# A graph layer on eight cores: GpSimd's large work to VectorE, contiguous transfers, plain float32 messages, new orders

**Trace summary.** One profiled execution on the slowest core, in us unless ns is written; L12 is line 12 of the kernel. 1 busy time (PEld: TensorE's weight loads), 2 busy tenths in 40 slices (PEclk: granted clock), 3 DMA queues, 4 the chain that ended last, 5 costly groups with the idle time before them and its releaser, 6 DMA issues.

```text
span 87.9 us, 1692 instructions; the slowest of 8 cores (84.2 to 87.9 us)
## 1 busy us (share of the span) xinstructions
PE 65.5 (75%) x416; PEld 60.6 (69%) x416; DVE 53.8 (61%) x172; ACT 43.0 (49%) x102; POOL 40.1 (46%) x78
## 2 busy tenths in 40 slices
PE   0003296948995907999999999459999999999900
PEld 0002285948894906998998999348989999989700
DVE  2320594268999799758000979994768682473760
ACT  0005132088748945393796859263657402074430
POOL 5119359139896995056994196950500000014000
PEclk9999999999999995559999999999999999999999
DMA  0869999730000000000000000000000000200003
GB/s 6 157 70 79 344 265 294 272 149 18 0 0 4 7 0 0 0 0 4 0 0 7 0 0 0 0 0 0 0 0 7 0 0 0 95 24 11 4 0 119
DMA packets 2602, 4.26 MB, mean 48 GB/s; under 512 B 288, under 2 KB 1568, under 8 KB 2592
## 3 DMA queue, kind: packets, MB, share of 16 engines
q1 hardware_dynamic: 2592, 4.14, 18.0%
HBM read 3.62 MB, written 0.52 MB: 47 GB/s over the span
## 4 chain that ended last, share of the span: by engine, by line
PE 47%; DMA 12%; DVE 11%; issue 11%; SPq 7%; ACT 6%; DVEq 1%; POOL 1%; ACTq 0%; POOLq 0%
DMA hh_raw<-hh 12%; PE bank L550 8%; PE bank L551 7%; PE bank L552 7%; PE bank L680 6%; PE bank L681 6%; PE bank L682 6%; PE bank L557 3%; DVE affL L1231 2%; DVE y L1158 2%; SPq L346 2%; ACT yfar L819 2%; SPq L344 2%; PE bank L701 2%; DVE n L1102 1%
## 5 line engine op out<-in xcount | busy, mean ns | idle before, releaser
L680 PE MATMUL bank<-diffH,w2H 128*128 128x256 f32 x34 | 9.8, 287 | 0.0
L681 PE MATMUL bank<-diffL,w2H 128*128 128x256 f32 x34 | 9.6, 283 | 0.0
L682 PE MATMUL bank<-diffH,w2L 128*128 128x256 f32 x34 | 9.6, 282 | 0.0
L499 POOL TENSOR_TENSOR x<-hT,zT 128x512 f32<-128x512 f32 x2 | 2.6, 1299 | 15.1 <-ACT zT L819 15.1
L473 POOL TENSOR_TENSOR w2L<-w_raw,w2H 128x512 fp32r<-128x512 f32 (+1 forms) x6 | 7.7, 1320 | 0.0
L557 PE MATMUL bank<-ident 128*128 128x128 f32 x42 | 6.5, 313 | 0.0
L681 PEld LDWEIGHTS bank<-diffL,w2H 128*128 128x128 f32 x34 | 6.4, 189 | 0.0
L680 PEld LDWEIGHTS bank<-diffH,w2H 128*128 128x128 f32 x34 | 6.4, 189 | 0.0
L682 PEld LDWEIGHTS bank<-diffH,w2L 128*128 128x128 f32 x34 | 6.4, 189 | 0.0
L557 PEld LDWEIGHTS bank<-ident 128*128 128x128 f32 x42 | 6.3, 232 | 0.0
L1074 DVE TENSOR_SCALAR maskT<-adjT_sb 128x512 fp32r<-128x512 f32 x4 | 1.7, 425 | 7.4 <-DMA adjT_sb<-adjT 7.3
(11 more groups left out here) (170 smaller groups left out, 238.8 us busy)
## 6 DMA issues: line engine op xcount, KB each, us to landing
adjT_sb<-adjT SPq DMA_DIRECT2D x4, 256.0 KB, 9.1
w_raw<-conv SPq DMA_DIRECT2D x1, 576.0 KB, 11.7
w_raw<-conv SPq DMA_DIRECT2D x1, 512.0 KB, 11.1
out<-c SPq DMA_DIRECT2D x4, 128.0 KB, 1.8
ih_raw<-ih SPq DMA_DIRECT2D x1, 384.0 KB, 11.9
x_sb<-x SPq DMA_DIRECT2D x2, 128.0 KB, 2.7
x_sb<-x SPq DMA_DIRECT2D x1, 256.0 KB, 7.7
hh_raw<-hh SPq DMA_DIRECT2D x1, 192.0 KB, 10.5
```

The source lines that it names most:

```text
L680: pe.matmul(result, w2H[:, k, :], mH[:, :, window], start=first, stop=False)
L681: pe.matmul(result, w2H[:, k, :], mL[:, :, window], start=False, stop=False)
L682: end = pe.matmul(result, w2L[:, k, :], mH[:, :, window], start=False, stop=last)
```

**Timings so far.**

| what | value |
|---|---|
| time, median of 3 runs | 88.99 us (88.73 to 89.2) |
| span of the profiled execution, slowest core | 87.9 us (cores: 84.2 to 87.9) |
| TensorE (PE) busy | 65.5 us, 75% |
| VectorE (DVE) busy | 53.8 us, 61% |
| ScalarE (ACT) busy | 43.0 us, 49% |
| GpSimd (POOL) busy | 40.1 us, 46% |
| TensorE busy in 24 to 30, 30 to 40, 40 to 50 us | 5.02, 7.52, 10.00 us |
| TensorE busy in 50 to 60, 60 to 70, 70 to 80 us | 7.76, 10.00, 10.00 us |

**Task.**

```python
# x: (32, 256, 128), adj: (32, 256, 256) of 0 and 1
h = maximum(layernorm(x), 0)
e = leaky_relu((h @ W) @ (a1 + a2), 0.2)[:, :, None]     # one score a row
att = softmax(where(adj > 0, e, -9e15), axis=2)
x = x + elu(att @ (h @ W))
h = maximum(layernorm(x), 0)
# on h, channels first: conv1 (1 tap), conv2 (17 taps), each with a batch norm
c = relu(bn1(conv1(h)));  x_conv = relu(bn2(conv2(c)) + h)
s = h @ w_se.T + b_se                                    # 3 features
A = exp(-squared_distance(s, s)) * adj
x_nmp = A @ relu(h @ w_msg.T + b_msg)
gi = concat([x_conv, x_nmp]) @ w_ih.T + b_ih             # gates r, z, n
gh = h @ w_hh.T + b_hh
r = sigmoid(gi_r + gh_r);  z = sigmoid(gi_z + gh_z)
out = x + (1 - z) * tanh(gi_n + r * gh_n) + z * h
```

**Patch.** All large passes of GpSimd go to VectorE (low parts of weights, weight sums, differences and their low parts, half of the masking, the old state), and so do the shares of the softmax; GpSimd keeps small work. Each transfer has a DRAM tensor of its own, and ScalarE's queue issues seven of the loads. The messages are one float32 matmul a block, without the split. The PSUM banks are assigned anew, `spare` is no longer called, conv2's high and low passes on the odd phase are separate, ScalarE takes the shared part of conv2 out of PSUM, and all four lists are in new orders; the last two results are put together in another way. The diff, cut to its core:

```diff
@@ sync
-            for u in UNITS_OF_PAIR[0]: sp.dma_start(x_sb[:, t, b], x[:, t, b]) ...
-            att, adj 0, adj 1, x of unit 2, mid, ms_bias, adj 2, adj 3, hh, conv2 (2 cuts), ih
+            load_x(0); load_adj(0); load_x(2); load_adj(2); mid; load_conv2(0); load_conv2(1)
@@ gpsimd
-            def weigh(u), total(u), shares(u), mid_weights(), hh_weights(), conv2_sums(i), conv2_low(n),
-                ih_weights(), differences(t), differences_low(t), mask_affinity(t, g), old_state(t)
             constants()
+            rstd(0, var0, var0_ready, rstd0, rstd0_ready)
+            attention_vector()
+            rstd(1, var0, var0_ready, rstd0, rstd0_ready)
+            pads()
...
+            vectors()
             rstd(2, var1, var1_ready, rstd1, rstd1_ready)
+            shifts(2, mv1, rstd1, rstd1_ready, shift1, shift1_ready)
@@ tensor
-                        last = passes(P_ms[t][g][:, MS * h:MS * (h + 1)], hTH[:, t, tok], hTL[:, t, tok], w_msH, w_msL, True, True)
+                    last = pe.matmul(P_ms[t][g][:, MS * h:MS * (h + 1)], hT[:, t, 128 * j:128 * (j + 1)], w_ms,
+                                     start=True, stop=True)
+            def common_high(t, n0, n1):
+                pe.wait_ge(oddH_ready, t + 1)
+                for n in range(n0, n1):
...
+                    pe.matmul(result, w2H[:, k, :], mH, start=(n == 0), stop=False)
+                    pe.matmul(result, w2L[:, k, :], mH, start=False, stop=False)
+            def common_low(t, n0, n1):
+                pe.wait_ge(oddL_ready, t + 1)
...
-            spare(P_z[3], 4)
-            spare(P_y[0], 5)
-            spare(P_y[0], 2)
-            spare(P_conv2[0], 10)
...
+            conv2_parts(0, 25, 26)
+            hidden_state(2)
+            aggregate(0)
+            aggregate(1)
+            messages(2)
+            conv1(2)
+            messages(3)
+            hidden(0, 1)
+            nmp_gate(0, 0)
+            conv_gate_high(0, 0)
+            nmp_gate(0, 1)
+            common_high(1, 0, 1)
...
+            conv_gate_low(0, 0)
+            conv2_parts(1, 10, 11)
+            conv_gate_high(1, 0)
+            common_low(1, 0, 1)
...
@@ scalar
+            loads()      # x 1, adj 1, att, adj 3, ms_bias, hh, ih
             attention_weights()
+            row_counts(0)
             front(0)
-            mid_weights()
-            row_counts(0)
+            front(1)
+            row_counts(1)
             sums_out(0)
-            row_counts(1)
-            hh_weights()
-            front(1)
...
+            far_part(1)
+            elu(0)
+            conv2_high(0)
+            w1_weights()
+            hh_weights()
...
             new_state(2)
-            new_state(3)
             update_gate(2)
             update_gate(3)
+            new_state(3)
@@ vector
+            def row_shares(u):        # weighed, difference, den, reciprocal, shares: five small passes
+            def conv2_sums(i), conv2_low(n), w1_weights(), hh_weights(), ih_weights(),
+                differences(t), differences_low(t), old_state(t), conv2_residual(t)
...
+            row_shares(0)
+            conv2_sums(0)
+            row_shares(1)
+            attended(0)
+            conv2_sums(1)
+            grown(0)
...
+            conv2_low(0)
+            row_shares(2)
+            normalise(1, x1, mv1, rstd1, rstd1_ready, n1, n1_ready[1])
+            w1_weights()
+            hidden_low(0)
+            attended(2)
+            hidden_low(1)
+            hh_weights()
+            conv2_low(1)
...
-            gated(2)
-            gated(3)
-            result(2)
-            result(3)
+            kept_state(2)
+            taken_state(2)
+            kept_state(3)
+            taken_state(3)
+            kept_sum(2)
+            kept_sum(3)
+            last_result(2)
+            last_result(3)
```

More of the change, by code:

```diff
@@ L34 @@
 S3 = 3
-MS = D + S3 + 1
+MS = D + S3
 EPS = 1e-5
@@ L240, in bass_gnn_kernel @@
         rstd1_ready = sem("rstd1_ready")
-        n1_ready = sem("n1_ready")
+        shift1_ready = sem("shift1_ready")
+        n1_ready = [sem(f"n1_ready{u}") for u in range(len(UNITS))]
         hT_full = sem("hT_full")
@@ L334, in _, with load_x, load_adj, load_conv2 @@
         def _(sp):
-            for u in UNITS_OF_PAIR[0]:
+            def load_x(u):
                 t, b = blocks(u)
[L338 to L351, removed]
+                sp.dma_start(x_sb[:, t, b], x[u]).then_inc(x_loaded[u], 16)
+            def load_adj(q):
+                sp.dma_start(adjT_sb[:, q // 2, q % 2], adjT[q]).then_inc(adj_loaded[q], 16)
+            def load_conv2(i):
+                k0, k1 = CONV2_CUTS[i]
+                sp.dma_start(w2_raw[:, k0:k1, :], conv2[i]).then_inc(conv2_loaded[i], 16)
+            load_x(0)
+            load_adj(0)
+            load_x(2)
+            load_adj(2)
+            sp.dma_start(mid_raw[:, :], mid).then_inc(mid_loaded, 16)
+            load_conv2(0)
+            load_conv2(1)
             for q in range(GRAPHS):
@@ L444, in total @@
[L444 to L454, removed]
@@ L546, in _, with passes @@
+            rstd(2, var0, var0_ready, rstd0, rstd0_ready)
+            shifts(2, mv0, rstd0, rstd0_ready, shift0, shift0_ready)
+            row_kinds(2)
+            row_kinds(3)
+            rstd(0, var1, var1_ready, rstd1, rstd1_ready)
+            rstd(1, var1, var1_ready, rstd1, rstd1_ready)
+            vectors()
+            rstd(2, var1, var1_ready, rstd1, rstd1_ready)
+            shifts(2, mv1, rstd1, rstd1_ready, shift1, shift1_ready)
         @block.tensor
         def _(pe):
-            def passes(result, wH, wL, mH, mL, start, stop):
-                pe.matmul(result, wH, mH, start=start, stop=False)
-                pe.matmul(result, wL, mH, start=False, stop=False)
-                return pe.matmul(result, wH, mL, start=False, stop=stop)
+            def passes(result, wH, wL, mH, mL, start, stop, shared=False):
+                pe.matmul(result, wH, mH, start=start, stop=False, skip_group_check=shared)
+                pe.matmul(result, wL, mH, start=False, stop=False, skip_group_check=shared)
+                return pe.matmul(result, wH, mL, start=False, stop=stop, skip_group_check=shared)
@@ L567, in degrees @@
                     for hj in range(HALVES):
-                        last = pe.matmul(P_deg[q][:, 2 * hi:2 * hi + 2], maskT[:, t, g, hj, 128 * hi:128 * (hi + 1)], maskT[:, t, g, hj, N:N + 2],
-                                         start=(hj == 0), stop=(hj == HALVES - 1))
+                        last = pe.matmul(P_z[q][:, DEG + 2 * hi:DEG + 2 * hi + 2], maskT[:, t, g, hj, 128 * hi:128 * (hi + 1)],
+                                         maskT[:, t, g, hj, N:N + 2], start=(hj == 0), stop=(hj == HALVES - 1))
                 last.then_inc(deg_full, 1)
@@ L615, in conv1 @@
                 t, c = columns(u)
-                pe.wait_ge(mid_low, 1)
+                pe.wait_ge(w1_low, 1)
                 pe.wait_ge(hTH_ready, u + 1)
-                if t == 1:
-                    pe.wait_ge(aff_ready, 2)
-                pe.matmul(P_c1[t][:, c], w1H, hTH[:, t, c], start=True, stop=False)
-                pe.matmul(P_c1[t][:, c], w1L, hTH[:, t, c], start=False, stop=False)
+                pe.wait_ge(*[(wa_ready, 1), (y_ready, len(UNITS))][t])
+                pe.matmul(P_c1[t][:, c], w1H[:, :], hTH[:, t, c], start=True, stop=False)
@@ L648, in hidden @@
                 else:
[L650 removed]
+                    pe.wait_ge(*[(common_ready, 1), (npre_ready, 2)][t])
                 result = (P_r, P_up, P_nh)[gate]
@@ L677, in conv2_parts @@
                     if t == 0:
                         pe.wait_ge(w2_low, group_of(k) + 1)
-                    window = slice(a, a + N // 2)
-                    pe.matmul(result, w2H[:, k, :], mH[:, :, window], start=first, stop=False)
-                    pe.matmul(result, w2H[:, k, :], mL[:, :, window], start=False, stop=False)
-                    end = pe.matmul(result, w2L[:, k, :], mH[:, :, window], start=False, stop=last)
-                    if n + 1 == COMMON:
-                        end.then_inc(odd_full, 1)
@@ L685, in conv2_parts @@
-                    if n + 1 == len(PARTS):
-                        end.then_inc(conv2_full, 1)
+                    pe.matmul(result, w2H[:, k, :], mH, start=(n == 0), stop=False)
[3 more added lines that the diff above has]
+                for n in range(n0, n1):
+                    k, result, mH, mL = part(t, n)
+                    last = pe.matmul(result, w2H[:, k, :], mL, start=False, stop=(n + 1 == COMMON))
+                if n1 == COMMON:
+                    last.then_inc(odd_full, 1)
@@ new lines, in conv2_parts @@
+            def conv2_parts(t, n0, n1):
+                pe.wait_ge(diffL_ready, t + 1)
+                if n0 == COMMON:
+                    pe.wait_ge(*[(hT_ready, 1), (xcp_ready, 2)][t])
+                for n in range(n0, n1):
+                    k, result, mH, mL = part(t, n)
```

(249 more changed lines are left out.)

671 lines of the change are left out of this document (274 added, 397 removed).

**Outcome.** The edit saved 10.3% of the run time.

The changed kernel takes 79.98 us (median of 4 runs, 79.53 to 80.15), the kernel before 89.03 us (88.73 to 89.2) beside it. The ratio is 0.897, 95% interval 0.893 to 0.901: faster by 9.05 us.

The account below looks back on a forecast made before the run. Bound to about 34 us by a serial chain of DMA, VectorE, ScalarE and GpSimd, then by TensorE and a tail of 4.5 us; 89.0 - 4 - 2.2 - 0.8 + 1 + 1.5 = 84.5, more overlap: 83.5 us (79.5 to 88.0).

Parts of the forecast that it names:

- GpSimd slows VectorE in the front: Front: beside GpSimd's weight passes one normalisation pair of VectorE takes 2.70 us, without them 0.60 us.
- The front: Up to the start of the convolution: new orders, earlier masks and moved weight passes take 4 us off.
- the middle: Convolution stretch on TensorE: 2.2 us off for spare matmuls, 0.8 off for messages, 1 us added for waits on VectorE.
- the likeliest case: Whole kernel: a little more overlap in the middle than counted brings the sum of 84.5 to 83.5 us.
- two issuing engines: Front: loads issued from two engines bring the masks earlier; part of the 4 us, no size of its own.
- the split of the hh weights: Front: ScalarE waits 3.60 us for these weights before the second graph's rows; the new order puts it behind the attention work.
- the ten spare matmuls: Middle, in TensorE's path: they take 2.23 us and go, counted as 2.2 us off.
- the messages: Middle: a single plain float32 message pass instead of three takes perhaps 0.8 us off in all.
- new waits on VectorE: Middle: TensorE waits anew on VectorE, which gains work; 1 us added.
- the clock: TensorE at about 33 to 42 us: its lowered clock comes back in some form; nothing counted.
- some 17 us more: Middle: work that VectorE gains, worked out from some twenty-five passes of 0.4 to 0.7 us.
- The tail: After the last gate: VectorE has eight 0.43 us passes instead of four in sequence; 1.5 us added.

**Why the prediction was right, and which of its terms were mis-sized.**

The forecast was 83.5 us (79.5 to 88.0), faster with a chance of 0.85; measured were 79.98 us, 0.5 us above the low end. The sign was right, and so was the reading that GpSimd slows VectorE in the front. The front was forecast at -4 us and came to -5.1 us; the middle was forecast at -2 us, -3 with the overlap that the likeliest case adds, and came to -5.8 us, in large part for reasons that the forecast did not have. That the time still fell into the range is owed to the width of the range.

**The main cause.** GpSimd's large passes beside VectorE were what slowed the kernel before, and taking them away gives about half of the gain. With only four of them moved to VectorE, in the old orders, the kernel took 84.08 us, 4.75 us less than before; with all weight passes put back on GpSimd in the changed kernel it took 85.22 us, 5.2 us more than the changed one, although VectorE then had less to do. A normalisation pair of VectorE took 2.70 us beside them and 0.60 us without, a pass of 8 columns 1.67 us instead of 0.17. The Trainium skill, *SBUF — State Buffer*, "Who interferes with whom", says that VectorE with two SBUF inputs contends with a GpSimd instruction that reads SBUF, and that the later one is blocked until the first ends. The trace agrees for the 8-column pass, which has two inputs: it ended 0.04 us after GpSimd's. Passes with one tensor as input were held up as well: the normalisation pair, and a cast of 8 columns that took 0.75 us instead of 0.16.

**The front: -4 us forecast, -5.1 us measured.** The slowed normalisation was one reason, and rightly named: moving four passes brought 2.9 us. That two issuing engines would bring a gain by earlier masks was wrong: with all loads issued by one engine in the old order the changed kernel took 79.00 us, no slower than with the new loads. The masks came 1.5 us earlier with the new loads and then waited for the attention vector. The Trainium skill, *DMA: Bandwidth & Descriptors*, "Issuing engines are not separate DMA queues", says that issuing from several engines saves only the time to issue. The run fits that, but it changed the order along with the engines. That the split of the hh weights stood in the way (3.60 us of ScalarE) was not run by itself; the trace leaves some 2.2 us of the front for it and the other orders together.

**The middle: here the sum failed.** The steps were: 2.2 us off for the ten spare matmuls, 0.8 for the messages, 1 us added for new waits on VectorE, and nothing for the clock.
- *The clock.* "I expect the lowered clock of TensorE at about 33 to 42 us to come back in some form, and count nothing for it" left out a gain. Before, the half clock (1.2 instead of 2.4 GHz) followed a hole of 2.2 us and covered 33 to 40 us, where TensorE had dense work: matmuls of 512 columns started 0.43 us apart instead of 0.23. With four passes moved, no hole opened there, and the same matmuls took 3.50 us instead of 5.88, which is 2.4 us for the pace alone. The changed kernel runs its dense part at full clock too. On its slowest core the trace shows half clock at 23 to 29 us, but matmuls of 258 columns start 0.22 us apart at 25 us in both kernels, so the half pace there is nothing that the change brought.
- *The waits of VectorE.* The forecast added 1 us for them, because VectorE gained work. The two waits before, 1.3 and 1.0 us at 55 and 58 us, went away instead, and after 24 us the changed kernel has none above 0.3 us. VectorE was not short of time: the large passes of 512 columns that it gained take 0.7 us each where GpSimd took 1.3, and its own passes run undisturbed. Its busy time rose only from 53.8 to 55.5 us, where the forecast had some 17 us more. By an estimate from the groups that both kernels have, its old passes took some 10 us less (the second normalisation 1.2 us instead of 3.3, the 8-column pass 0.3 instead of 1.8, the masked affinity's low part 2.7 instead of 3.9, and others).
- *The spare matmuls.* Taking only these out of the kernel before gained nothing (89.34 and 90.05 us, against 88.7 to 89.1): TensorE then waited 3.0 us instead of 1.3 for the features that VectorE was late with, and half clock followed. They were on the chain of waits, but the next wait took the time back. A row of the chain prices a removal only if the engine finds its next work ready. In the changed kernel it does, so the 2.2 us may stand there; that was not run.
- *The messages.* The 0.8 us for one pass instead of three was not run by itself.

**The tail: +1.5 us forecast.** In the trace it grew by 1.6 us, from 4.8 to 6.3. With the old tail alone the changed kernel took 79.11 us, 0.9 us less, and its tail 5.3 us, so the new order of the last results makes up about 1 us of it; the two intervals touch. The direction held; the forecast counted VectorE's four more passes and not that the old order makes the gates wait for the new state.

**What stays open.** With four passes moved the kernel takes 84.08 us, and the whole change 79.98 us. Loads and tail are not behind these 4 us, since both run the other way. By the traces 2.2 us of it lie in the front (31.59 to 29.39 us) and 2.7 in the middle (45.57 to 42.87 us), and the longer tail takes 1.6 back. In the middle of the kernel with four passes moved, two things stand out that the changed kernel does not have: the ten spare matmuls (40.29 to 42.52 us) and one wait of 1.2 us for VectorE. By these rows they come to 3.4 us, more than the 2.7; how the time splits between them, the new interleaving and the shorter messages was not run. That orders decide part of it is seen in the run with all of GpSimd's large passes moved in the old orders: 85.98 us, because the low part of the hh weights came 2.0 us late and the half clock followed.

**What to carry to other kernels.**

Before counting a GpSimd pass as free, look for VectorE rows of the same moment that take longer than their group's usual time, and at what waits for them; moving a few such passes to VectorE can win even where VectorE is the busier engine. A hole ahead of dense matmul work can cost twice, as a wait and as half clock after it (here 2.2 and 2.4 us). A removal on the chain of waits is worth what the next wait leaves of it.

**What was not expected of the hardware.**

VectorE's passes for the attended rows, which have one operand in PSUM, were not held up: four of them took 1.11 us in the kernel before, beside GpSimd's low part of conv2, and 1.13 us in the changed kernel without it. And TensorE's pace need not show in the granted clock of a stretch: on one core of the changed kernel the trace grants 1.00 from 24 to 28 us, while matmuls of 258 columns start 0.215 us apart there, as on the core that was granted 0.50; 256 columns start 0.12 us apart at 29 us. The Trainium skill, *TensorE: Matmul & The Clock Gate*, "What's actually happening", says that the half rate is the default state and that activity releases it. The traces agree in part: in the convolution the pace was half behind holes of 2.2, 2.0 and 3.0 us (the kernel before, the one with all large passes moved, the one without the spare matmuls), and stayed full behind holes of 1.0 to 1.3 us (the kernel before, the one with four passes moved).
